# A two-layer graph network: x transposed by block loads and VectorE instead of TensorE, with a new order on all engines

### What is the reference?

```python
# layer 0, attention (x: 32x256x256)
Q, K, V = x @ Wq, x @ Wk, x @ Wv
sc = where(adj == 0, -inf, Q @ K^T / 16)        # a row with no edge: all 0
y = x + softmax(sc) @ V @ Wo + bo
h = layer_norm(y) * gamma0 + beta0
# layer 1
for j in (0, 1):
    mask = (adj == j + 1)
    part[j] = (mask / (mask.sum(-1) + 1e-13)) @ h
out = relu(concat(part) @ W + b) + h
out = layer_norm(out) * gamma1 + beta1
```

### What does the change do?

- x of each graph is loaded a second time, by four DMAs, into `x_blocks`, so that partition 32j+r holds the 32-wide pieces of rows r, r+32, ... of x for column block j. One VectorE transpose of 32x32 blocks then writes x transposed into PSUM (`xT_ps`). The four TensorE transposes of x go.
- `kind` has two buffers. ScalarE makes it earlier; VectorE makes `mask_n` of graph c in step c, not in step c-1, in between its other work; SyncE issues the turns of graph c in step c, behind the block loads of graph c+3; ScalarE copies the turned mask of graph c-1 in step c, in two halves, the first ahead of `nb_hi`.
- Banks: the transposed probabilities share a bank with the scores, and the second attention output one with v; the waits of TensorE follow from that.
- The second attention tile is finished ahead of the first; the last addition and the store of a graph come one step later (one step more in all); GpSimd makes x + bo later in its step.

```diff
         x_s = sb("x_s", [P, 2, T, D])
+        x_blocks = sb("x_blocks", [P, 2, C, N // Q, Q])
         adj_s = sb("adj_s", [P, 2, T, N], I32)
-        kind = sb("kind", [P, T, N], BF16)
+        kind = sb("kind", [P, 2, T, N], BF16)
...
         q_ps = xT_ps = BQ
-        v_ps = pT_ps = BV
-        s_ps = BS
+        v_ps = BV
+        s_ps = pT_ps = BS
         z_ps = [BZ0, BZ1]
-        o_ps = [BO0, BS]
+        o_ps = [BO0, BV]
         nb_ps = [BN0, BN1]
...
+            def load_blocks(p, c):
+                for j in range(P // Q):
+                    sp.dma_start(x_blocks[j * Q:(j + 1) * Q, c % 2, :, :, :],
+                                 x[p + c].rearrange("(i r) (k j q) -> j r k i q", r=Q, j=P // Q, q=Q)[j])\
+                      .then_inc(blocks_in[c % 2], 16)
...
+            load_blocks(0, 0)
+            load_adj(0, 0)
             load(0, 0)
-            load_adj(0, 0)
             sp.wait_ge(qk_in, 32)
+            load_blocks(0, 1)
             load(0, 1)
             load_adj(0, 1)
 
             def step(p, c):
-                if there(c + 1):
-
-                    wait(sp, mask_n_set, T * J * (p + c + 2))
-                    wait(sp, masks_set, J * (p + c))
+                if there(c - 4):
+
+                    wait(sp, out_set, p + c - 3)
+                    sp.dma_start(out[p + c - 4].rearrange("(t p) d -> p t d", p=P),
+                                 y1[:, (c - 4) % 2, :, :]).then_inc(stored[(c - 4) % 2], 16)
                 if there(c + 3):
 
                     wait(sp, kind_set, p + c + 2)
                     load_adj(p, c + 3)
-                if there(c + 1):
-                    turn(c + 1)
+                if there(c):
+
+                    wait(sp, mask_n_set, T * J * (p + c + 1))
+                    wait(sp, masks_set, J * (p + c - 1))
                 if there(c + 3):
 
                     wait(sp, xT_made, p + c + 2)
+                    load_blocks(p, c + 3)
+                if there(c):
+                    turn(c)
+                if there(c + 3):
+
                     wait(sp, x_bo_set, p + c + 2)
                     load(p, c + 3)
-                if there(c - 3):
-
-                    wait(sp, out_set, p + c - 2)
-                    sp.dma_start(out[p + c - 3].rearrange("(t p) d -> p t d", p=P),
-                                 y1[:, (c - 3) % 2, :, :]).then_inc(stored[(c - 3) % 2], 16)
 
...
                     wait(pe, q_hi_set, p + c + 1)
-                    wait(pe, y0_set, T * (p + c))
+                    wait(pe, pT_lo_set, p + c)
...
-                    wait(pe, pT_lo_set, p + c)
+                    wait(pe, y0_set, T * (p + c))
...
                     z_tile(p, c, 0)
-                if there(c + 1):
-
-                    wait(pe, x_in[(c + 1) % 2], dma_count(p, c + 1))
-                    wait(pe, q_lo_set, p + c + 1)
-                    for t in range(T):
-                        for k in range(C):
-                            mm = pe.transpose(xT_ps[:, k * N + t * P:k * N + (t + 1) * P],
-                                              x_s[:, (c + 1) % 2, t, k * P:(k + 1) * P], ident[:, :])
-                    mm.then_inc(xT_made, 1)
                 if there(c):
 
                     wait(pe, prob_set, T * (p + c + 1))
-                    wait(pe, v_lo_set, p + c + 1)
                     for t in range(T):
...
                     wait(pe, pT_hi_set, p + c + 1)
-                    wait(pe, scored, T * (p + c + 1))
+                    wait(pe, v_lo_set, p + c + 1)
...
+            def float_mask(p, c, j):
+
+                act.activation(maskT[:, c % 2, :, j, :], mask_t[:, c % 2, j, :, :], ACT.Copy)\
+                   .then_inc(masks_set, 1)
+
             def edge_kind(p, c):
 
                 wait(act, adj_in[c % 2], dma_count(p, c))
-                wait(act, mask_n_set, T * J * (p + c))
-                wait(act, no_edge_set, p + c)
-                act.activation(kind[:, :, :], adj_s[:, c % 2, :, :].bitcast(U32), ACT.Identity,
+                wait(act, mask_n_set, T * J * (p + c - 1))
+                wait(act, no_edge_set, p + c - 1)
+                act.activation(kind[:, c % 2, :, :], adj_s[:, c % 2, :, :].bitcast(U32), ACT.Identity,
                                bias=minus_edge[:, 0:1], scale=2.0 * EDGE).then_inc(kind_set, 1)
 
             def step(p, c):
+                if c == -1:
+                    act.wait_ge(const_set, 3)
+                    edge_kind(p, 0)
+                if there(c - 1):
+                    squares(0, p, c - 1)
                 if there(c):
                     wait(act, q_made, p + c + 1)
                     act.activation(flat(qT_hi), q_ps[:, :], ACT.Copy).then_inc(q_hi_set, 1)
                 if there(c - 1):
-                    squares(0, p, c - 1)
+
+                    wait(act, turned[(c - 1) % 2], turn_count(p, c - 1))
+                    wait(act, nb_made, C * (p + c - 2))
+                    float_mask(p, c - 1, 0)
                 if there(c - 2):
                     for d in range(C):
                         wait(act, nb_made, C * (p + c - 2) + d + 1)
@@ -400,6 +421,7 @@
                 if there(c - 1):
                     for t in range(T):
                         norm(0, p, c - 1, t)
+                    float_mask(p, c - 1, 1)
                 if there(c):
 
                     for t in range(T):
@@ -416,6 +438,7 @@
                     act.activation(flat(pT_hi), pT_ps[:, :], ACT.Copy).then_inc(pT_hi_set, 1)
                 if there(c + 1):
                     wait(act, xT_made, p + c + 2)
+                    wait(act, v_made, p + c + 1)
                     act.activation(flat(xT_hi), xT_ps[:, :], ACT.Copy).then_inc(xT_hi_set, 1)
                 if there(c - 1):
 
@@ -423,21 +446,11 @@
                     wait(act, nb_made, C * (p + c - 1))
                     act.activation(flat(h_hi), h[:, (c - 1) % 2, :, :].rearrange("p t d -> p (t d)"),
                                    ACT.Copy).then_inc(h_hi_set, 1)
+                if there(c + 2) and c >= 0:
+                    edge_kind(p, c + 2)
                 if there(c - 3):
                     for t in range(T):
                         norm(1, p, c - 3, t)
-                if there(c):
-
-                    wait(act, turned[c % 2], turn_count(p, c))
-                    wait(act, nb_made, C * (p + c - 1))
-                    for j in range(J):
-                        act.activation(maskT[:, c % 2, :, j, :], mask_t[:, c % 2, j, :, :], ACT.Copy)\
-                           .then_inc(masks_set, 1)
-                if c == -1:
-                    act.wait_ge(const_set, 3)
-                    edge_kind(p, 0)
-                if there(c + 2):
-                    edge_kind(p, c + 2)
 
...
+                edge_kind(0, 1)
...
-                    dve.tensor_scalar(mask_n[:, c % 2, t, j, :], kind[:, t, :], (2 * j + 1) * EDGE, DEGREE_EPS,
+                    dve.tensor_scalar(mask_n[:, c % 2, t, j, :], kind[:, c % 2, t, :], (2 * j + 1) * EDGE, DEGREE_EPS,
...
+            def score(p, c, t):
+
+                if t == 0:
+                    dve.wait_ge(const_set, 3)
+                    wait(dve, s_made, p + c + 1)
+                    wait(dve, no_edge_set, p + c + 1)
+                dve.tensor_tensor_reduce(out=neg_score[:, t, :], in0=s_ps[:, t * N:(t + 1) * N],
+                                         in1=no_edge[:, c % 2, t, :], scale=-SCALE, scalar=3.0e38,
+                                         op0=ALU.add, op1=ALU.min,
+                                         accum_out=neg_max[:, t:t + 1]).then_inc(scored, 1)
+
...
                 if there(c):
                     wait(dve, q_hi_set, p + c + 1)
                     low(flat(qT_lo), q_ps[:, :], flat(qT_hi)).then_inc(q_lo_set, 1)
+                if there(c - 1):
+                    wait(dve, mask_n_set, T * J * (p + c))
+                    wait(dve, z_b_set, T * (p + c - 2))
+                    dve.reciprocal(inv_degree[:, (c - 1) % 2, :], degree[:, (c - 1) % 2, :])\
+                       .then_inc(inv_degree_set, 1)
+                if there(c - 2):
+                    wait(dve, nb_hi_set, C * (p + c - 2) + 1)
+                    low(nb_lo[:, 0, :], nb_ps[0][:, :], nb_hi[:, 0, :]).then_inc(nb_lo_set, 1)
+                if there(c):
+                    masks(p, c, 0)
+                    score(p, c, 0)
+                if there(c - 2):
+                    wait(dve, nb_hi_set, C * (p + c - 1))
+                    low(nb_lo[:, 1, :], nb_ps[1][:, :], nb_hi[:, 1, :]).then_inc(nb_lo_set, 1)
+                if there(c):
+                    score(p, c, 1)
+                    masks(p, c, 1)
                 if there(c + 1):
-                    masks(p, c + 1, 0)
-                if there(c - 2):
-                    for d in range(C):
-                        wait(dve, nb_hi_set, C * (p + c - 2) + d + 1)
-                        low(nb_lo[:, d, :], nb_ps[d][:, :], nb_hi[:, d, :]).then_inc(nb_lo_set, 1)
-                if there(c):
-
```

(80 more changed lines are left out.)

### Where does the old version spend its time?

How to read it: one execution, slowest core, us unless ns; L and a number is a source line. 1 busy time by engine, 2 the same in 40 slices (tenths; PEclk the granted TensorE clock), 3 DMA queues, 4 the chain that set the end, 5 groups by cost and what they waited for, 6 DMA issues and landing times.

```text
span 411.9 us, 10079 instructions
## 1 busy us (share of the span) xinstructions
PE 381.7 (93%) x2844; PEld 362.2 (88%) x2844; DVE 323.3 (78%) x1094; ACT 335.1 (81%) x836; POOL 316.8 (77%) x396
## 2 busy tenths in 40 slices
PE   4686999999999999999999999999999999999770
PEld 3575999899999999999999999999999999999660
DVE  2545788888898888898888888888988898887721
ACT  1345788899898989998998989898989989998742
POOL 2105658888888898888888888988888888887864
PEclk9869999999999999999999999999999999999966
DMA  8621233433353233333332322333333323211001
GB/s 226 181 52 35 69 78 103 105 84 96 83 85 102 74 92 102 102 102 102 76 102 76 100 85 78 95 102 102 102 101 77 100 78 94 72 44 46 29 25 51
DMA packets 63424, 36.12 MB, mean 88 GB/s; under 512 B 36528, under 2 KB 63408, under 8 KB 63408
## 3 DMA queue, kind: packets, MB, share of 16 engines
q1 hardware_dynamic: 61200, 33.83, 31.0%
q10 hardware_dynamic: 2208, 2.10, 1.9%
HBM read 19.14 MB, written 8.39 MB: 67 GB/s over the span
## 4 chain that ended last, share of the span: by engine, by line
PE 82%; POOL 6%; ACT 4%; DMA 3%; issue 2%; DVE 1%; POOLq 0%; ACTq 0%; SPq 0%; DVEq 0%
PE bank L219 21%; PE bank L223 21%; PE bank L220 21%; PE bank L262 13%; PE bank L328 4%; PE bank L319 3%; DMA adj_s<-in_adj_dram 2%; POOL rstd L607 1%; ACT square L378 1%; DMA wk_s<-in_L_gnn_Wk_dram 1%; ACT y L369 1%; POOL y L653 1%; POOL h_lo L645 1%; ACT prob L407 1%; DVE v_lo L457 1%
## 5 line engine op out<-in xcount | busy, mean ns | idle before, releaser
L369 ACT ACTIVATE y<-y,affine 128x256 f32<-128x256 f32 x128 | 69.9, 596 | 19.2 <-POOL affine L611 19.2
L219 PE MATMUL bank<-w_lo,nb_hi 128*128 128x256 f32 x256 | 69.9, 295 | 1.6 <-ACT nb_hi L399 1.6
L220 PE MATMUL bank<-w_hi,nb_hi 128*128 128x256 f32 x256 | 66.7, 283 | 0.0
L378 ACT ACTIVATE square<-y,ln_sum 128x256 f32<-128x256 f32 x128 | 63.4, 498 | 3.2 <-DVE y L506 2.8
L645 POOL TENSOR_TENSOR h_lo<-h,h_hi 128x512 fp32r<-128x512 f32 x32 | 41.6, 1300 | 22.6 <-ACT h_hi L424 22.6
L223 PE MATMUL bank<-w_hi,nb_lo 128*128 128x256 f32 x256 | 51.7, 284 | 0.1
L219 PEld LDWEIGHTS bank<-w_lo,nb_hi 128*128 128x128 f32 x256 | 49.2, 192 | 2.7 <-ACT nb_hi L399 2.7
L625 POOL TENSOR_TENSOR x_bo<-x_s,bo_r 128x512 f32<-128x512 f32 x32 | 41.4, 1294 | 10.7 <-DMA bo_r<-in_L_gnn_bo_dram 7.0
L220 PEld LDWEIGHTS bank<-w_hi,nb_hi 128*128 128x128 f32 x256 | 49.2, 192 | 0.0
L476 DVE TENSOR_SCALAR_CACHE_REDUCE mask_n<-kind 128x256 bf16<-128x256 bf16 x128 | 48.0, 412 | 1.4 <-ACT kind L387 1.4
L457 DVE TENSOR_TENSOR nb_lo<-bank,nb_hi 128x512 fp32r<-128x512 f32 x64 | 41.3, 686 | 9.7 <-ACT nb_hi L399 6.9
(11 more groups left out here) (88 smaller groups left out, 1315.0 us busy)
## 6 DMA issues: line engine op xcount, KB each, us to landing
x_s<-in_x_dram SPq DMA_DIRECT2D x32, 256.0 KB, 2.9
adj_s<-in_adj_dram SPq DMA_DIRECT2D x32, 256.0 KB, 2.7
out_dram<-y SPq DMA_DIRECT2D x32, 256.0 KB, 2.2
mask_t<-mask_n SPq DMA_TRANSPOSE x64, 2.7
w_s<-in_L_gnn_W_dram ACTq DMA_DIRECT2D x1, 512.0 KB, 9.4
wq_s<-in_L_gnn_Wq_dram SPq DMA_DIRECT2D x1, 256.0 KB, 3.5
wk_s<-in_L_gnn_Wk_dram ACTq DMA_DIRECT2D x1, 256.0 KB, 4.0
wv_s<-in_L_gnn_Wv_dram ACTq DMA_DIRECT2D x1, 256.0 KB, 4.9
```

The lines of the kernel that those rows point to most:

```text
L219: pe.matmul(dst, a_hi, b_lo, start=(n == 0), stop=False)
L220: pe.matmul(dst, a_hi, b_hi, start=False, stop=False)
L369: act.activation(y, y, ACT.Identity, bias=affine[:, g % 2, layer, 0, t:t + 1], scale=affine[:, g % 2, layer, 1, t:t + 1]).then_inc(norm_se ...
L378: act.activation(square[:, T * layer + t, :], y[:, t, :], ACT.Square, scale=-float(D), bias=ln_sum[:, g % 2, layer, 0, t:t + 1], accum_out ...
```

### What were the times without the change?

| | before |
|---|---|
| median of 3 runs (lowest to highest) | 414.43 us (414.06 to 416.63) |
| profiled execution: time, span | 413.91 us, 411.9 us |
| mean granted clock of TensorE | 0.969 |
| busy share of the span: TensorE, VectorE, ScalarE, GpSimd | 93%, 78%, 81%, 77% |
| busy from 200 to 250 us: TensorE, VectorE, ScalarE, GpSimd | 50.0, 43.7, 45.9, 43.0 us of 50 |
| TensorE busy from 0 to 20 us, 20 to 40 us, 380 us to the end | 10.6, 15.4, 16.9 us |
| chain that ended last: TensorE, GpSimd, ScalarE, DMA | 82%, 6%, 4%, 3% |
| SyncE issues the turns of three graphs in a row at | 199.82, 211.07, 222.54 us |
| DMA: packets, bytes, share of the DMA engines on the SyncE queue | 63,424, 36.12 MB, 31.0% |

### What was expected?

TensorE was taken as the bound before the change, about 11.3 us per graph; the new ring and longer start then gave 11.3 to 11.9 us, 0 to +19 us in all. Taking +6 us, it predicted 420 us, range 401 to 440.

### Did it help?

Run time went up by 5.1%.

The changed kernel takes 436.85 us, the median of 4 runs (434.9 to 437.34), against 415.52 us of the kernel before beside it (414.06 to 416.63, 4 runs). The ratio is 1.0507, with a 95% interval from 1.0453 to 1.056: slower by 5%. The profiled execution has a span of 435.3 us, where before had 411.9 us: 23.4 us more.

What follows compares the result with a forecast made beforehand.

Steps and rivals of the forecast that it cites:

- ring across steps: From mask copy through VectorE and SyncE to the turned mask: 11.1 to 11.5 us per graph, before any load delay.
- 10.9 us would be its floor: TensorE, per graph: four transposes fewer save 0.43 us of about 11.3 us; with TensorE still the limit, near 401 us.
- VectorE's added instruction: VectorE, per graph: one 128x512 instruction more raises busy time from 9.9 to about 10.5 us, just under 10.9.
- The engine part of the ring: Float copy, nb_hi, subtractions, mask operations, scores, block transpose and handoffs: 5.3 to 5.7 us per graph.
- SyncE's part: SyncE's queue, per graph: four block loads at about 0.46 us each, then two turns; 1.8 + 1.25 + 2.7 = 5.8 us.
- The 2,048 short runs: SyncE's queue: 2,048 runs of 128 bytes ahead of the turns were expected to add 0 to 1 us per graph.
- The start is 1 us longer: Start of the kernel: the added load makes it about 1 us longer.
- The end is at +6 us: Whole kernel: 11.3 to 11.9 us per graph against 11.3 gives 0 to +19 us; +6 was taken.
- The strongest way to the other side: Block loads drain during the turns' issue, handoffs are short, the ring closes within 10.9 us: about 402 us; faster had 0.39.

### Why the prediction named the cause and missed the size

**Main cause of the outcome.** The change put four block-load DMAs (the second load of x, for VectorE's transpose) in front of the turns, the two transposing DMAs of the edge masks, in SyncE's queue, and at the same time made those masks one step later than before. A ring across steps came into being: ScalarE's copy of the turned mask, nb_hi, nb_lo on VectorE, the masks of the next graph, the block transpose, SyncE's four issues, the turns, and the next copy. It takes 12.2 us (5.26 us on the engines, 3.06 us for SyncE's four issues, 3.88 us for the turns), and TensorE, which needed 11.35 us per graph before, waits for it: 16.0 us in total between 100 and 350 us, where it never waited before. With three of the four block loads moved behind the turns, nothing else changed, the step was 10.88 us and the kernel took 397.38 us in place of 436.85 us: 0.966 of the time of the kernel before, where the change as made took 1.051 of it. With one block load left out it was 11.52 us a step, with the four halved 10.97 us.

- **TensorE has 0.43 us per graph less to do without its transposes of x, so 10.9 us would be its floor.** Right. With at most one block load ahead of the turns the step was 10.88 us with VectorE's transpose and 11.28 us with TensorE's: 0.40 us apart.
- **VectorE's added instruction costs 0.65 us and just fits.** Right in outcome: it took 0.72 us, and VectorE was busy in 48.2 of 50 us in the kernel that kept TensorE full. The Trainium skill's page "VectorE: DVE Perf Modes", section "The three transpose paths", gives 311 ns on VectorE, as separate 32x32 blocks, and 390 ns on TensorE for a 128x128 bf16 transpose. No run here had that case; for four float32 tiles in a row the traces show the other order, 0.72 us on VectorE against 0.43 us by which TensorE moves on. The trade pays for which engine has room, not for a faster transpose.
- **The engine part of the ring, from ScalarE's copy of the turned mask to the block transpose, is 5.3 to 5.7 us.** Right, at its low edge: 5.26 us from the copy of the mask to SyncE's first issue.
- **SyncE's part is four block issues at 0.46 us, then turns that land 1.25 + 2.7 us later, 5.8 us together.** This is the step that failed: the four issues were priced by a row of the plain load of x, 0.46 us for 256 long rows, and they took 0.75 us each, 3.0 us together instead of 1.8 us. The turns were priced right (3.9 us). The missing 1.2 us goes around the ring once per graph; with block loads of half the size, which do take 0.46 us each, the step was 10.97 us, even below the 11.1 to 11.5 us of this sum, and 436.85 us became 402.96 us.
- **The 2,048 short runs ahead of the turns delay them by 0 to 1 us in the queue.** No such delay showed. The turns landed 2.5 to 2.7 us after their issue in the changed kernel, as before. What the short runs cost in the steady part is SyncE's time to issue them, not the DMA engines'. The Trainium skill's page "DMA: Bandwidth & Descriptors", section "Issuing engines are not separate DMA queues", says that the time of the sequencer to start a DMA is usually small beside the DMA itself. In this trace it is 0.75 us for a load that lands 2.6 us after its own issue, and four in a row are 3.0 us ahead of the turns.
- **The start is 1 us longer by the added load.** Too small: the first copy of q came 5.7 us later. Three other kernels with the same start had it 3.8 to 4.5 us later than before, so the size varies by 2 us from run to run. With no block load at the start (and TensorE's transposes) it came 2.0 us earlier than before. The run with adj loaded first took 398.14 us against 397.38 us, with the first copy at 23.38 us: it is the block loads and adj together in the crowded start, not their order.
- **The end is at +6 us, of a sum of 0 to +19 us.** Measured +21 us. The two terms that were too small, 1.2 us of issuing per step and some 3 to 5 us at the start, are larger than the whole forecast. The sum was also cut short: a ring of 11.1 to 11.5 us with a delay of 0 to 1 us is 11.1 to 12.5 us, and the prediction went on with 11.3 to 11.9 us and gave no reason. The measured 12.22 us lies within the full sum, but by luck, since the delay that could have filled it did not occur and the issues that did fill it were priced too low. To take a value near the low edge was a mistake too, as the unknown terms could only lengthen the step.
- **The strongest way to the other side was that the ring closes within TensorE's 10.9 us, 402 us.** The changed kernel doesn't do that, but the one with three loads behind the turns does, at 397.4 us. Some 2 us of the difference to the named 402 us are the chip, on which the kernel before took 412.44 us in place of 414.43 us. What the rest is made of isn't separated. The prediction had no term for the new order, and that alone, with TensorE's transposes kept and one block load ahead of the turns, took 401.0 us against 412.44 us. Of the 9.4 us between the profiled executions 6.3 us lie in the start and the first four steps, where TensorE's clock was also granted higher (1.2 GHz for 3.4 us in place of 10.2 us); which share is the order's and which the clock's stays open.

### What carries over to other kernels?

When a buffer's producer is moved one pipeline step later, follow the whole way around from the consumer of one graph to the consumer of the next, with the issuing queue as one of its engines: an engine that isn't busy can still hold the step by what stands ahead of the one DMA that others wait for. Issue first what has a consumer within the step, and behind it what has slack of two steps. Price an issue by a row of the same access pattern, and look at the last steps of a trace, where one kind of work has run out: here the last step, 10.86 us, foretold the 10.88 us of the kernel with three loads behind the turns.

### What did the runs show of the hardware?

- Issuing a block load of 512 runs of 128 bytes took SyncE 0.58 us for the DMA instruction itself and about 0.75 us from one to the next; one of 256 such runs took 0.33 us and 0.46 us; plain loads of x and adj, of 256 rows of 1 KB, took 0.37 to 0.57 us at 195 to 230 us of the traces. The one weight load of 512 rows of 1 KB took 0.47 us on ScalarE's queue, so the number of rows alone doesn't explain it.
- 67,584 more packets, 65,536 of them the 128-byte runs, with the DMA share of the SyncE queue up from 31.0% to 42.5%, did not change the landing time of the turns (2.7 us before, 2.5 us after).
- In the crowded first 17 us it was different: block loads issued at 1.8 to 4.7 us, behind adj, landed 6.8 to 13.0 us after their issue, the last at about 17 us, with the DMA engines 90% busy or more in each microsecond from 3 to 12 us.
- A VectorE block transpose of 128x512 float32 from SBUF into PSUM took 0.72 us, against 0.69 us for a subtraction of the same shape.
- TensorE's granted clock was 1.2 GHz from 18 to 25 us in the kernel before, behind a stretch without a matmul from 14.0 to 16.9 us, and it stayed there from 20 to 24 us though TensorE was busy all of these 4 us. With three block loads behind the turns TensorE had no matmul from 12.1 to 19.8 us, and the clock was 1.2 GHz from 15 to 29 us.
